# Loads of the stacked query and key parts: block rows outermost instead of blocks outermost

## The chip, the core and the metric

The kernel runs on one core of one Trainium2 chip. The metric is the device time of one execution in microseconds. The core has a TensorE (PE in the profile, with PEld for its weight loads), a VectorE (DVE), a ScalarE (ACT), a GpSimd (POOL), a SyncE (SP) that issues most transfers, and 16 DMA engines that carry them out.

## The reference, cut to what matters

```
h = token_mixer(...)                 # x [64 batch, 256, 64, 2] times generated kernels, h [64, 256 tokens, 256]
h = h + attention(layernorm(h))      # 16 heads of 16; the odd outputs of the rotation are zero,
                                     # so 8 values of each head take part in q . k; causal softmax
h = h + experts(layernorm(h))        # 8 experts, top 2 of each token, capacity, silu
```

Only the middle line is touched. For each batch element (256 tokens) the scores are q . k over 8 values for each of 16 heads. To keep float32 accuracy with bf16 matmuls, q and k are each split into three bf16 parts, and six of the nine products of parts are summed: q0k0, q0k1, q0k2, q1k0, q1k1, q2k0. They are stacked along the contraction of one matmul: 6 x 8 = 48 rows.

## The kernel before, in words

The program has three parts one after the other: `token_mixer`, `attention_and_routing` and `expert_mlps`. The attention part is a software pipeline over 64 batch elements. One step (`step(i, p)` on every engine) does for element p the masked exponentials and the weighted sums, for element p+1 the scores whose maxima are needed ahead of the exponentials, for element p+3 the normalisation, the projections to q, k and v and the split into parts, and for element p-1 the routing. The middle of the stage is a loop of four steps an iteration.

What SP does in a step is written out in one order (lines 555 to 612), and SP takes one after the other, with its waits:

1. Store of split weights (L543, 512 KB), load of the next raw weights (L552, 256 KB), load of x0 for p+4 (L567, 256 KB).
2. When the maxima of p+1 are there (`nT_ready`, last written by VectorE's L970): store of their three parts to memory, two transfers (L573, 12 KB each), wait until they have landed, then load of them back as three more rows of `q_st`, two transfers (L578, 12 KB each). TensorE waits for these ahead of its first matmul of the next step (`max_in`, line 1033; the matmuls are L1043).
3. Store of the routed rows of p-1 (L584, 264 KB).
4. When the parts of p+3 are there (`split_ready`): store of them (L589, 384 KB), wait until they have landed, then twelve loads of the stacks (L606), 768 KB in all. Then the store of base (L612, 256 KB).

TensorE works in its own written order: the projections L1109 are its last matmuls in a step, L1043 the first of the next.

The stacks `q_st` and `k_st` have 128 partitions, two groups g of 64. Of each group 48 partitions hold six blocks of eight rows, one row of a block for each of the eight values of a head; a row is 2048 bf16 values (eight heads by 256 tokens), 4 KB. In `q_st` the blocks are part 0 three times, part 1 twice, part 2 once; in `k_st` they are parts 0, 1, 2, then 0, 1, then 0. One load fills k blocks: (part, k, ahead) in the lists of lines 598 and 599, with k = 3, 2 and 1, so 24, 16 and 8 partitions. `ahead` is 0 where the same part is read k times, and 2 where the next part is read. The loads fill the stacks of element p+3; TensorE needs them in the scores of the step after the next (`stack_in`, line 1085).

A matmul contracts over the 48 rows of both stacks, so all that counts is that row r of `q_st` and row r of `k_st` belong to the same value and the intended pair of parts.

Of the kernel before, what the change touches and what calls it, by code (L numbers as in the profile page):

```python
# [13 lines left out]
B, T, H = 64, 256, 256  # L14
# [6 lines left out]
P = 128  # L21
# [18 lines left out]
def settle(engine, passed):  # L40


    engine.sem_inc(passed, 1)  # L43
# [273 lines left out]
def attention_and_routing(nc, h0, rows, slots, out, parts, maxes, counts, wsrc, wtab, w_qk, w_v, w_o, router, b_qk, b_v, b_o, rope,  # L317
# [21 lines left out]
    with ExitStack() as ctx:  # L339
# [153 lines left out]
        def stages(i, p):  # L493

            if not isinstance(i, int):
                return True, True, True, True
            return 0 <= p < B, 0 <= p + 1 < B, 0 <= p + 3 < B, 0 <= p - 1 < B

        def num(i, p, k=0):

            return i * 4 + (p + k + 1)
# [5 lines left out]
        def first(i, p, k=0):  # L507

            return isinstance(i, int) and p + k < 0
# [6 lines left out]
        def _(sp):  # L516
# [14 lines left out]
            def rows_of(dram, i, p):  # L531
                return dram[bass.ds(i * (4 * T) + p * T, T), :].rearrange("(j q) h -> q j h", j=J)
# [12 lines left out]
            def quarters(i, p):  # L545
                s3, s2, s1, r = stages(i, p)
                if r:
                    sp.wait_ge(wq_low, num(i, p, -1))
                    settle(sp, passed)
                    keep_quarter(i, p)  # L550
                if not isinstance(i, int) or 0 <= p < B - 1:
                    sp.dma_start(wraw[:, (p + 1) % 2], wsrc[bass.ds(i * 4 + p + 1, 1)].rearrange("o q c -> q (o c)"))\  # L552
                      .then_inc(wraw_in[(p + 1) % 2], 16)

            def step(i, p):
                s3, s2, s1, r = stages(i, p)
                n = num(i, p, 3)
                m = (p + 3) % 2
                quarters(i, p)
                if not isinstance(i, int) or p + 4 < B:  # L560

                    if not first(i, p, 2):
                        sp.wait_ge(hb_ready, num(i, p, 2))
                        settle(sp, passed)
                        sp.wait_ge(xn_ready, num(i, p, 2))
                        settle(sp, passed)
                    sp.dma_start(x0[:, p % 2], rows_of(h0, i, p + 4)).then_inc(x_in[p % 2], 16)  # L567
                if s2:

                    sp.wait_ge(nT_ready, num(i, p, 1))  # L570
                    settle(sp, passed)
                    for j in range(J):
                        sp.dma_start(maxes[(p + 1) % 2, :, :, j, :].rearrange("a h t -> h a t"),  # L573
                                     msplit[j * NH:(j + 1) * NH]).then_inc(max_out, 16)
                    sp.wait_ge(max_out, 32 * num(i, p, 1))
                    settle(sp, passed)
                    for g in range(2):
                        sp.dma_start(q_st[64 * g + KS:64 * g + KM, (p + 1) % 4].rearrange("r s t -> r (s t)"),  # L578
                                     maxes[(p + 1) % 2, :, g * SLABS:(g + 1) * SLABS]
                                     .rearrange("a s j t -> a (s j t)")).then_inc(max_in[(p + 1) % 2], 16)  # L580
                if r:
                    sp.wait_ge(slot_ready, num(i, p, -1))
                    settle(sp, passed)
                    sp.dma_start(rows_of(rows, i, p - 1), xa[:, (p - 1) % 2]).then_inc(rows_out[(p - 1) % 2], 16)  # L584
                if s1:

                    sp.wait_ge(split_ready, n)
                    settle(sp, passed)
                    sp.dma_start(parts[m].rearrange("a f t -> f a t"),  # L589
                                 split[:].rearrange("f a x t -> f (a x) t")).then_inc(parts_out, 16)  # L590
                    sp.wait_ge(parts_out, 16 * n)
                    settle(sp, passed)
                    if not first(i, p, -1):

                        sp.wait_ge(e_pe, 6 * num(i, p, -1))
                        settle(sp, passed)
                    for g in range(2):
                        for x, stack, groups in ((0, q_st, ((0, 3, 0), (1, 2, 0), (2, 1, 0))),
                                               (1, k_st, ((0, 3, 2), (0, 2, 2), (0, 1, 2)))):
                            row = 64 * g  # L600
                            for part, k, ahead in groups:

                                src = parts[m, 2 * part + x, 64 * g:64 * g + 64, :]\
                                    .rearrange("(d s) t -> d (s t)", d=HD)
                                src = bass.AP(src.tensor, src.offset, [[ahead * P * T, k], *src.ap])
                                sp.dma_start(stack[row:row + k * HD, (p + 3) % 4]  # L606
                                             .rearrange("r s t -> r (s t)"), src).then_inc(stack_in[m], 16)
                                row += k * HD
                if s3:
                    sp.wait_ge(base_ready, num(i, p))  # L610
                    settle(sp, passed)
                    sp.dma_start(rows_of(out, i, p), base[:, p % 2]).then_inc(base_out[p % 2], 16)  # L612

            pipeline(sp, step)
            sp.wait_ge(rank_read, B)
            sp.dma_start(counts, carry[:]).then_inc(counts_out, 16)
# [1039 lines left out]
```

## Time and profile before

| | |
|---|---|
| Median of 3 runs | 4323.81 us (4312.96 to 4340.12) |
| Profiled execution | 4314.16 us, span 4312.4 us |
| TensorE busy | 3674.2 us, 85% of the span |
| VectorE busy | 2671.5 us, 62% |
| Mean granted TensorE clock, whole span | 0.872 |

A granted clock of 1.00 is 2.4 GHz and 0.50 is 1.2 GHz. The page's strip of 40 slices shows where in the span TensorE is granted less. The view of waits tells who waited for whom in total; the timeline shows instructions in order of time, those that issue a transfer with the time that the issue took (not the transfer); the view of stretches gives for a stretch the busy time of each engine, the granted clock, and how much of the 16 DMA engines was in use.

### The profile page before, as it was taken

To read this page: it belongs to the slowest core of one execution; us is meant where nothing else is said; L and a number is where in the kernel's file an instruction comes from. 1 tells how busy PE (TensorE), PEld (TensorE's weight loads), DVE (VectorE), ACT (ScalarE), POOL (GpSimd) and SP (SyncE) were. 2 spreads that over 40 slices of the span, in tenths; PEclk is the share of its full clock that TensorE was granted. 3 is DMA by queue.
4 is the path that set the end of the run, shared out by engine and by line. 5 is a ranking of instruction groups with operands and counts; after the bars stand their busy time and mean duration, and the time that the engine had idled before them with its cause. 6 is when DMAs were issued, how large, how long until landed. Compare 5 with 4: busy or idle time off the path is not lost. (4 is left out here: it accounts for less than half of the span.)

```text
span 4312.4 us, 81260 instructions
## 1 busy us (share of the span) xinstructions
PE 3674.2 (85%) x26151; PEld 2753.3 (64%) x26280; DVE 2671.5 (62%) x7614; ACT 1106.3 (26%) x1820; POOL 2041.8 (47%) x1888
## 2 busy tenths in 40 slices
PE   3748888878887878888787848999999999999998
PEld 2534554545454544454454527899889889989887
DVE  8956666666666756676666734555555555555554
ACT  4722232222232322222232311121212112121211
POOL 1224344343444444444444435555656565665654
PEclk9878787787787878787888868999999999999999
DMA  2532333343333333333334313332333332332320
GB/s 64 130 100 67 79 83 84 75 83 76 84 80 95 73 88 66 94 79 85 80 83 93 77 42 80 69 59 40 82 80 47 73 84 43 55 65 40 79 50 2
DMA packets 287268, 313.80 MB, mean 73 GB/s; under 512 B 99725, under 2 KB 230768, under 8 KB 284832
## 3 DMA queue, kind: packets, MB, share of 16 engines
q1 hardware_dynamic: 201568, 208.08, 20.2%
q0 software_dynamic: 85440, 102.33, 12.5%
q8 instruction: 153, 2.51, 0.4%
q14 instruction: 107, 0.88, 0.1%
HBM read 433.01 MB, written 148.69 MB: 135 GB/s over the span
## 5 line engine op out<-in xcount | busy, mean ns | idle before, releaser
L1560 PE MATMUL ps_y<-wb,hT 128*128 128x256 f32 x6816 | 834.9, 284 | 0.0
L1560 PEld LDWEIGHTS ps_y<-wb,hT 128*128 128x128 f32 x6816 | 822.2, 192 | 0.1
L1545 PE MATMUL ps_h<-xT_f,wa 128*128 128x512 f32 x3408 | 794.9, 393 | 24.7 <-DMA wa<-split_weights,at 22.1
L911 DVE TENSOR_REDUCE nmax<-psm 128x2 f32<-128x512 f32 (+1 forms) x768 | 510.6, 687 | 488.2 <-PE psm L1097 478.9
L1545 PEld LDWEIGHTS ps_h<-xT_f,wa 128*128 128x128 f32 x3408 | 640.8, 190 | 157.7 <-issue 26.7
L1416 ACT ACTIVATE h_raw<-ps_h 128x512 f32<-128x512 f32 x568 | 339.6, 598 | 1372.2 <-PE ps_h L1545 1372.2
L642 ACT ACTIVATE pt<-pse 128x1024 f32<-128x1024 f32 x384 | 388.9, 1023 | 1166.0 <-PE pse L1048 1164.1
L699 POOL TENSOR_TENSOR rstd<-rstd,halfneg 128x2 f32<-128x2 f32 x128 | 91.3, 713 | 1138.5 <-DVE rstd L801 1138.0
L1397 POOL DMA_INDIRECT out_rows<-ys,tok x284 | 490.7, 1728 | 100.4 <-issue 85.9
L1514 DVE TENSOR_SCALAR ys<-ps_y,gate 128x256 f32<-128x256 f32 x284 | 124.4, 479 | 522.5 <-PE ps_y L1560 522.5
L53 DVE TENSOR_TENSOR hT<-h_raw,hT 128x512 fp32r<-128x512 f32 x568 | 393.4, 693 | 19.6
L1043 PE MATMUL pse<-q_st,k_st 51*128 51x128 bf16 (+1 forms) x2048 | 185.3, 292 | 252.7 <-DMA q_st<-max_parts 252.7
L1093 PE MATMUL psm<-k_st,q_st 48*128 48x128 bf16 (+1 forms) x2048 | 348.0, 280 | 32.4 <-DVE nmax L911 15.2
L48 DVE CAST hT<-h_raw 128x512 fp32r<-128x512 f32 x568 | 243.3, 428 | 176.4 <-ACT h_raw L1416 176.2
L1354 POOL DMA_INDIRECT x<-token_rows,tok x284 | 287.3, 1012 | 86.7 <-issue 84.9
L1348 POOL DMA_INDIRECT wb<-split_weights,at x70 | 69.6, 994 | 467.3 <-PE ps_y L1560 467.3
L753 POOL DMA_INDIRECT expert_slots<-tag,slot x256 | 252.3, 986 | 71.5 <-issue 69.2
L1043 PEld LDWEIGHTS pse<-q_st,k_st 51*128 51x128 bf16 x2048 | 67.1, 104 | 340.8 <-issue 286.1
L1097 PE MATMUL psm<-mask,identb 128*128 128x512 bf16 x767 | 282.6, 368 | 0.0
L1093 PEld LDWEIGHTS psm<-k_st,q_st 48*128 48x128 bf16 x2048 | 130.4, 104 | 201.4 <-issue 132.2
L312 PE MATMUL ps_mix<-gen,c_in 128*128 128x256 f32 x512 | 140.9, 438 | 105.3 <-DVE gen L277 67.9
L1065 PE MATMUL psb<-pt,vaug 128*32 128x256 f32 x2048 | 204.5, 479 | 15.7 <-ACT pt L642 15.7
(197 smaller groups left out, 5282.7 us busy)
## 6 DMA issues: line engine op xcount, KB each, us to landing
split_weights<-wspl SPq DMA_DIRECT2D x64, 512.0 KB, 11.9
split_parts<-split SPq DMA_DIRECT2D x64, 384.0 KB
token_rows<-xa SPq DMA_DIRECT2D x64, 264.0 KB, 2.2
h<-mixed SPq DMA_DIRECT2D x128, 128.0 KB, 2.3
x<-h SPq DMA_DIRECT2D x64, 256.0 KB, 11.0
wraw<-in_wsrc SPq DMA_DIRECT2D x64, 256.0 KB, 11.7
out_rows<-base SPq DMA_DIRECT2D x64, 256.0 KB, 11.8
q_st<-split_parts SPq DMA_DIRECT2D x128, 96.0 KB
```

What stands on the lines that cost most here:

```text
L53: return engine.tensor_tensor(out, x, high_part.bitcast(FP32), ALU.subtract)
L642: nc.scalar.activation(pt[:, k, :], pse[:, k % 2].rearrange("q a t -> q (a t)"), ACT.Exp).then_inc(e_exp, 1)
L753: g_.indirect_dma_start(slots, bass.IndirectOffsetOnAxis(slot[:, q, k, j:j + 1], 0), tag[:, q, j:j + 1], None, bounds_check=ROWS - 1, oob_ ...
L911: v.tensor_reduce(nmax[:, j, g, s0:s0 + ns], psm[:, k % 2].rearrange("q (s t) -> q s t", s=ns), AX.X, ALU.max, negate=True).then_inc(m_red, 1)
L1043: mm(pse[:, k % 2, g, s * w:(s + 1) * w], k_st[rows, p % 4, s0 + s, j * P:(j + 1) * P], q_st[rows, p % 4, s0 + s, T - w:T], start=(s == 0) ...
L1093: mm(psm[:, k % 2, s * w:(s + 1) * w], q_st[rows, (p + 1) % 4, s0 + s, j * P:(j + 1) * P], k_st[rows, (p + 1) % 4, s0 + s, 0:w], start=(s ...
L1097: mm(psm[:, k % 2].rearrange("q (s t) -> q s t", s=ns)[:, :, w - P:w], identb[:], mask[:, 0, 0:ns], start=False, stop=True).then_inc(m_pe, 1)
L1354: g.indirect_dma_start(x[:, q, t, :], None, rows, bass.IndirectOffsetOnAxis(tok[:, k, t:t + 1], 0), bounds_check=N - 1, oob_is_err=False). ...
L1397: g.indirect_dma_start(out, bass.IndirectOffsetOnAxis(tok[:, u, t:t + 1], 0), ys[:, b, t, :], None, bounds_check=N - 1, oob_is_err=False, ...
L1416: nc.scalar.activation(h_raw[:, fb % HB], ps_h[:, fb % HB], ACT.Silu).then_inc(silu_done, 1)
L1545: hmm = mm(ps_h[:, fb % HB], wa[:, a, kc, fb * P:(fb + 1) * P], xT[:, o, kc], start=(kc == k == 0), stop=(kc == KC - 1 and k == 2))
L1560: ymm = mm(ps_y[:, t // 2, t % 2], hT[:, b, a, fb, t * P:(t + 1) * P], wb[:, o, fb], start=(fb == k == 0), stop=(fb == FB - 1 and k == 2))
```

## The change

The source of each of the twelve loads of L606 is described with its dimensions in another order: before, the k blocks are outermost and the eight rows of a block second; now the eight rows are outermost and the k blocks second. The destination is described as before. So the rows of a stack now lie as (value, block) and no longer as (block, value), in `q_st` and in `k_st` alike. The number of transfers, their bytes, the size of a row, and the instructions of all five engines with their order are the same.

```
                                 src = parts[m, 2 * part + x, 64 * g:64 * g + 64, :]\
                                     .rearrange("(d s) t -> d (s t)", d=HD)
-                                src = bass.AP(src.tensor, src.offset, [[ahead * P * T, k], *src.ap])
+                                src = bass.AP(src.tensor, src.offset, [src.ap[0], [ahead * P * T, k], *src.ap[1:]])
                                 sp.dma_start(stack[row:row + k * HD, (p + 3) % 4]
                                              .rearrange("r s t -> r (s t)"), src).then_inc(stack_in[m], 16)
```

## Rows read from the trace of the kernel before

**Rows 1.** Page: the span, and the granted clock in 40 slices (tenths)

```profile
span 4312.4 us, 81260 instructions
PEclk9878787787787878787888868999999999999999
```

**Rows 2.** Stretches, attention and experts: us, engines' busy time, PEclk, DMA share, GB/s

```profile
290.00:2545.00 2255.00, 1855.87 (x14785) 1108.77 (x14915) 1453.07 (x4743) 615.09 (x829) 953.23 (x940) 0.79 0.34 80
2610.00:4300.00 1690.00, 1663.53 (x10784) 1521.54 (x10784) 963.24 (x1910) 339.62 (x568) 988.42 (x766) 0.99 0.31 57
```

**Rows 3.** Waits, whole span: us in total, times, longest

```profile
PE pse L1043 <- DMA q_st<-max_parts: 252.7, 42, 12.6
```

**Rows 4.** L578 (load of the maxima): duration ns, first and last start us

```profile
L578 SPq DMA_DIRECT2D q_st<-max_parts x128: 244/257/271, 324.0 to 2524.4; - x128
```

**Rows 5.** Stretches of single steps and the gaps behind them (PE, PEld, DVE, ACT, POOL)

```profile
999.25:1028.07 28.82, 25.70 (x234) 16.66 (x234) 24.65 (x77) 9.57 (x13) 16.00 (x17) 0.94 0.36 78
1028.07:1037.22 9.15, 0.00 (x0) 0.00 (x1) 1.95 (x5) 0.00 (x0) 8.01 (x8) 0.63 0.15 53
1037.22:1072.46 35.24, 33.87 (x232) 18.72 (x234) 19.75 (x70) 9.71 (x13) 6.67 (x8) 0.66 0.32 77
...
1073.64:1102.25 28.61, 27.11 (x232) 17.70 (x234) 22.87 (x74) 9.52 (x13) 15.26 (x15) 0.88 0.42 90
...
1376.20:1383.80 7.60, 0.00 (x0) 0.00 (x0) 1.93 (x4) 0.00 (x0) 6.39 (x7) 0.66 0.14 49
1383.80:1415.85 32.05, 30.32 (x232) 17.70 (x234) 19.31 (x70) 9.71 (x13) 8.13 (x9) 0.76 0.35 93
```

**Rows 6.** Timeline of PE about two step starts: start us, us, [idle before]

```profile
1026.49 1.58 PE L1109 MATMUL psm<-xT,wqk 128*128 128x256 f32 x12
1037.22 0.61 PE L1043 MATMUL pse<-q_st,k_st 51*128 51x128 bf16 x8 [9.16 <-DMA q_st<-max_parts]
...
1073.64 0.40 PE L1043 MATMUL pse<-q_st,k_st 51*128 51x128 bf16 x8 [1.17 <-DMA q_st<-max_parts]
```

**Rows 7.** Timeline of SP's issues in three steps: start us, us

```profile
1009.93 1.95 SPq L606 DMA_DIRECT2D q_st<-split_parts  x3
...
1016.07 1.90 SPq L606 DMA_DIRECT2D k_st<-split_parts  x3
...
1024.47 3.86 SPq L573 DMA_DIRECT2D max_parts<-msplit  x2
1035.12 0.57 SPq L578 DMA_DIRECT2D q_st<-max_parts  x2
...
1067.41 0.80 SPq L573 DMA_DIRECT2D max_parts<-msplit  x2
1071.52 0.57 SPq L578 DMA_DIRECT2D q_st<-max_parts  x2
...
2043.46 0.80 SPq L573 DMA_DIRECT2D max_parts<-msplit  x2
2045.40 0.57 SPq L578 DMA_DIRECT2D q_st<-max_parts  x2
```

**Rows 8.** Timeline of DVE, the last part of the maxima

```profile
1021.99 0.28 DVE L970 TENSOR_TENSOR msplit<-mrest,msplit 32x128 bf16<-32x128 f32 x1
```

**Rows 9.** Page, DMA issues: count, KB each, median us from issue to landing

```profile
token_rows<-xa SPq DMA_DIRECT2D x64, 264.0 KB, 2.2
x<-h SPq DMA_DIRECT2D x64, 256.0 KB, 11.0
q_st<-split_parts SPq DMA_DIRECT2D x128, 96.0 KB
```

**Rows 10.** Stretches of 2 us in the gap that starts at 1028.07

```profile
1028.00:1030.00 2.00, 0.07 (x1) 0.00 (x0) 1.99 (x5) 0.00 (x0) 1.13 (x2) 1.00 0.20 69
1030.00:1032.00 2.00, 0.00 (x0) 0.00 (x0) 0.03 (x1) 0.00 (x0) 1.88 (x2) 0.61 0.17 62
```

**Rows 11.** L606, the loads of the query stack: issue ns min/median/max

```profile
L606 SPq DMA_DIRECT2D q_st<-split_parts x384: 418/622/874, 291.4 to 2472.4; - x192
```

More of the change, by code:

```diff
@@ L604, in step @@
                                     .rearrange("(d s) t -> d (s t)", d=HD)
-                                src = bass.AP(src.tensor, src.offset, [[ahead * P * T, k], *src.ap])
+                                src = bass.AP(src.tensor, src.offset, [src.ap[0], [ahead * P * T, k], *src.ap[1:]])
                                 sp.dma_start(stack[row:row + k * HD, (p + 3) % 4]
```

## The prediction, written before the changed kernel had run

> **What bounds the kernel now.** The strip of the page comes first [rows 1]: TensorE is granted 7 or 8 tenths of its clock through the first half of the span and 9 through the second. The view of stretches gives the two parts apart [rows 2]: 0.79 at 82% busy in attention (1855.87 of 2255.00 us), 0.99 at 98% busy in the experts. The experts are TensorE at full clock and the change doesn't touch them, nor the mixer. What is to be had lies in attention, in its idle time and in its clock.
>
> The waits say what the idle time is for [rows 3]: TensorE stands 252.7 us, in 42 gaps, for the load of the maxima, the first thing a step needs. The starts of that load give the mean step [rows 4]: 2524.4 - 324.0 = 2200.4 us over 63 steps, 34.9 us each. Single steps, cut at TensorE's first L1043 and last L1109 [rows 6], show a pattern of two [rows 5]. A step of 28.82 us at clock 0.94 is followed by a gap of 9.15 us; the next one takes 35.24 us at clock 0.66 and has next to no gap behind it (1.17 us); the one after is short again (28.61 us, clock 0.88). The same further on: a gap of 7.60 us, then a step of 32.05 us at 0.76. Both kinds have 232 to 234 matmuls. So the gap is paid twice: while TensorE stands, the granted clock falls to 0.61 [rows 10] and then 0.50, and the next step runs its matmuls slower (0.61 us against 0.40 for the same L1043 group [rows 6]). The slow step is long enough for the maxima to come in time, so the step behind it starts without a gap, short and hot, and runs into the next gap.
>
> Why does the load come late behind a short step? VectorE has the maxima ready at 1021.99 + 0.28 = 1022.27 [rows 8], 5.8 us ahead of TensorE's end (1028.07). SP's rows [rows 7]: their store is issued at 1024.47, and the issue of the two takes 3.86 us where it takes 0.80 in the other steps shown; the load behind it can only be issued at 1035.12, 10.65 us after the store. At 2043.46 the same took 1.94 us, at 1067.41 4.11 us. From the load's issue to TensorE's first matmul it is 2.1 us both times (1035.12 to 1037.22, 1071.52 to 1073.64). So some 7 to 9 us go into 24 KB, that is, into what stands ahead of it in the DMA engines. That is the twelve stack loads, issued from 1009.93 to 1017.97, and what comes after them. Compare [rows 9]: 264 KB that are stored ahead of the stack loads land in 2.2 us, 256 KB of x issued after them in 11.0 us. And the engines aren't all busy in that time: in the gap the DMA share is 0.20 and 0.17 [rows 10], 3.2 and 2.7 of 16 engines. A few engines have a queue, and a transfer is there only when its slowest piece is.
>
> **The change, part by part.** The bytes, the transfers, SP's order and every engine's instructions stay. Two things can move: how a load is dealt out over the 16 engines, and how long SP takes to issue it.
>
> *The deal.* I take it that a load goes to as many engines as its outermost dimension has entries in common on both sides, in equal runs. Before that is 3 for the 24-row loads, 2 for the 16-row ones and 8 for the 8-row ones; there are four of each. The busiest two engines then get 8 + 8 + 1 = 17 rows, times 4 = 68 rows of 4 KB, 272 KB of the 768; five engines get 4 rows and eight none. Now it is 8 for all: 3 + 2 + 1 = 6 rows, times 4 = 24 rows, 96 KB on each of eight. The rows fit the first: with the 2.7 to 3.2 busy engines at 62 to 69 GB/s, one moves 22 GB/s, so 4 KB takes 0.19 us, and 68 rows at least 13 us; with the loads spread over 16 engines 48 KB each would be gone in 2 to 3 us and nothing behind them would take 11 us. The Trainium skill, DMA: Bandwidth & Descriptors, section on why a DMA increments its semaphore by 16, states this deal: the slowest dimension that isn't 1 of each side counts, and the largest number up to 16 that divides both is the number of engines, the lowest-numbered ones. The same page's rules for kernel authors say that transfers to two partition halves both spray over all 16 engines; by that one nothing would change here (a rival below). The busy share of the gap speaks for the first.
>
> *What it does to the wait.* On the slowest engine the store of the maxima stands behind 272 KB of stack rows and a sixteenth of 1280 KB of other transfers (base 256, split weights 512, raw weights 256, x 256), 80 KB: 352 KB, from 1009.93 to the landing shortly ahead of 1035.12, 25.2 us. With 96 + 80 = 176 KB the same pace makes it 12.6 us, to 1022.5, and the store is issued at 1022.3 at the earliest. So it meets next to no queue: store to load 1.94 us, or 4.11 as at 1067.41 where no stack row can be in the way; load to TensorE 2.1 us. TensorE could start at 1022.4 + 1.9 + 2.1 = 1026.4, or at 1028.6, against its own end at 1028.07. The gap goes to 0, or to about 0.5 us in the worse case; I take 0.2 on average. The late issue of the store (1024.47 instead of 1022.3) goes with the queue, if it comes of it; if it stays, 2 us are added to both and the gap is 0.4 to 2.7 us.
>
> *What it does to the clock.* Without the gap the step behind is one that starts at clock 1.00 and not 0.50. Short steps behind a full-clock end take 28.82 and 28.61 us. Of the clock at a gap of 1.17 us the rows show no fall (1.00 before, step at 0.88 after, 28.61 us). I add 0.3 us a step for the rare fall that remains: one in 15 steps at 3.2 to 6.4 us (32.05 or 35.24 against 28.82).
>
> *The issue.* L606 takes 418 to 874 ns, median 622 [rows 11]; 12 are 8.0 us. Nothing shows the new shape's issue. Bounds: all twelve at 418 or at 874 ns, 5.0 or 10.5 us, so -3.0 or +2.5 us. I take no change. It is hidden: from the last stack load to SP's need at 1022.3 there are 4.3 us for three issues of about 0.6. At +2.5 us the store would be issued 0.5 us later, still nothing to little.
>
> *The stacks themselves* are needed a step and more after their load, so an earlier landing brings nothing by itself. Their rows are permuted alike, so the matmuls are as before.
>
> **The sum.** New step 28.7 + 0.2 + 0.3 = 29.2 us against 34.9: 5.7 us less, times 63 steps 359 us; I take off 9 us for the first and last steps, in which parts of the pipeline don't run, and get 350. The profiled execution took 4314 us (its span is 4312.4), so 3964 us. It lies 10 us under the median of the runs, so I say 3968. Next bound: in the short step VectorE is busy 24.65 of 28.82 us and TensorE 25.70; neither leaves room to be much shorter.
>
> Bounds: a step of 28.6 us without gap or fall gives 6.3 x 63 = 397 us, 3917 us. A step just behind the change's worst, 28.7 + 1.6 (late store) + 0.6, gives 30.9 and 252 us, 4062 us.
>
> **The rivals.**
> *The gap goes, the clock still swings.* Steps would go in turn at 28.7 and about 33.6 us (between 32.05 and 35.24), with no gap: 31.2 on average, plus 0.2, so 3.5 x 63 = 220 us less, 4094 us. For it: TensorE is only 89% busy in the short step (25.70 of 28.82), and that step's clock is 0.94, so it dips even there. Against it: in the dips of those steps it comes back by itself, and a step start with a gap of 1.17 us kept it. 14%.
> *Nothing changes*, because the loads were spread anyhow and the queue has another cause, say the repeated reading of the same rows (three times part 0), which stays. Then 4314 to 4324 us. Against it the 3 busy engines of the gap. 8%.
> *Slower: the new shape piles up.* If the deal isn't by the common count but the 8 against 24 or 16 makes the load go to one engine, that one has 192 rows: at 25.2 us for 352 KB (0.29 us a row) 55 us, at 0.19 us a row 36 us, in every step. The step becomes as long as that queue plus the maxima's way, 40 to 59 us: 320 to 1500 us more, 4640 us at the cheap end. It decides from the point where the busiest engine has more than its 68 rows. A dearer issue would have the same sign only beyond some 1.5 us for each, above anything in the rows. 4%.
> *The main case*: 74%, 3905 to 4065 us.
>
> **How the numbers follow.** Predicted is the main case's 3968 us. The range reaches up over the swinging clock, which is taken in, and leaves out no change and slower (12%) and some of the main case's edges: 3900 to 4115 us. About 1%, 43 us, is what can be told from no change; faster by more than that is the main case and the first rival, 0.88; within 1%, 0.08; slower, 0.04.
>
> **What would show it.** Right: the wait of L1043 for the maxima falls from 252.7 us to under 30; the starts of L578 lie 29 to 30 us apart on average; the clock of the attention part goes from 0.79 to 0.9 or more, with no step at 0.66 behind another; x lands in 3 to 5 us instead of 11.0; L573 to L578 takes 2 to 4 us in all steps. Wrong in the deal: the landing of x stays at 11 us. Wrong in the clock: gaps gone, but steps of 32 to 35 us remain. Wrong in the issue: L606 takes over 0.9 us. A new bound would show as TensorE waiting in a step's middle for VectorE or ScalarE, above the 3.1 us a step that it does now (28.82 - 25.70).

## The result, and the profile after

The changed kernel takes 4124.65 us in the median of 4 runs (4103.0 to 4136.13), against 4319.33 us for the kernel before in 4 runs (4312.96 to 4340.12). The ratio is 0.9535, with a 95% interval of 0.9478 to 0.9593: faster by 4.7%, where 8% was forecast. The median lies 10 us above the upper end of the forecast range. The profiled execution took 4135.4 us.

The page's granted clock in 40 slices (to set beside [rows 1]; the span is 4133.6 us):

```profile
PEclk9968887878888788878978879999999999999999
```

The view of stretches for attention and experts, and then for single steps and the gaps behind them (columns: length, busy PE, PEld, DVE, ACT, POOL, granted clock, DMA share, GB/s; [rows 2] and [rows 5]):

```profile
290.00:2370.00 2080.00, 1819.89 (x14790) 1100.30 (x14919) 1459.23 (x4750) 614.36 (x829) 956.73 (x943) 0.83 0.37 87
2440.00:4130.00 1690.00, 1656.16 (x10748) 1515.25 (x10746) 957.57 (x1895) 336.58 (x563) 986.36 (x763) 0.99 0.31 57
...
1129.60:1158.10 28.50, 25.54 (x233) 16.25 (x234) 24.21 (x77) 9.56 (x13) 15.63 (x17) 0.94 0.42 87
1158.10:1162.45 4.35, 0.00 (x0) 0.00 (x0) 2.09 (x5) 0.00 (x0) 3.46 (x4) 1.00 0.20 65
1162.45:1193.75 31.30, 29.78 (x234) 17.54 (x238) 19.34 (x70) 9.72 (x13) 11.34 (x12) 0.78 0.43 93
...
1222.55:1225.40 2.85, 0.02 (x2) 0.03 (x4) 1.89 (x4) 0.00 (x0) 1.92 (x3) 0.88 0.18 60
1225.40:1260.20 34.80, 33.44 (x236) 18.57 (x240) 19.70 (x70) 9.72 (x13) 12.61 (x13) 0.67 0.32 86
```

All of the gain is in attention; the experts' row is as before. In attention TensorE's idle time fell from 399 to 260 us (2255.00 - 1855.87 and 2080.00 - 1819.89) and its busy time by 36 us only. The pattern of two is still there, only with smaller gaps: 28.50 us, a gap of 4.35 (9.15 before), then a slow step of 31.30 us at clock 0.78. Even the gap of 2.85 us is followed by a step of 34.80 us at 0.67. Waits (us in total, times, longest) and the two sources of L578 and L606 (ns, first and last start; [rows 3, 4, 11]), and the landing times of the page ([rows 9]):

```profile
PE pse L1043 <- DMA q_st<-max_parts: 107.6, 37, 7.3
PEld pse L1043 <- DMA q_st<-max_parts: 18.2, 4, 6.5
...
L578 SPq DMA_DIRECT2D q_st<-max_parts x128: 247/255/271, 322.8 to 2345.3; - x128
...
L606 SPq DMA_DIRECT2D q_st<-split_parts x384: 454/657/1007, 293.5 to 2302.9; - x192
...
x<-h SPq DMA_DIRECT2D x64, 256.0 KB, 6.5
```

The mean step is (2345.3 - 322.8) / 63 = 32.1 us: 2.8 us less than the 34.9 of before, where 5.7 less were forecast. 63 times 2.83 is 178 us, and the spans differ by 178.8 (4312.4 - 4133.6). The deal over more engines shows in x, which lands in 6.5 us instead of 11.0, but not in the 3 to 5 forecast. SP's issues in the step that starts at 1129.60 (start us, us; [rows 7]):

```profile
1152.61 1.26 SPq L573 DMA_DIRECT2D max_parts<-msplit  x2
1160.12 0.57 SPq L578 DMA_DIRECT2D q_st<-max_parts  x2
```

The store is issued 23.0 us into the step, as forecast, and its issue takes 1.26 us instead of 3.86. But from it to the load behind it are still 7.51 us (10.65 in the step of rows 7), where 1.94 to 4.11 were forecast. This step is one of the worse ones: over the whole part the mean from store to load fell from 6.5 to 4.3 us, and 29 of 62 steps are above 4.11. A queue is still there.

### The profile page after: what moved, and what is told of

It is laid out like the page before. It is cut to its first block and busy times, and to the rows that moved or that the text cites. A ratio compares the mean times of both kernels' runs of the same rounds, so it can differ in the third digit from the quotient of the medians.

```text
span 4133.6 us, 81260 instructions
## 1 busy us (share of the span) xinstructions
PE 3640.6 (88%) x26151; PEld 2746.7 (66%) x26280; DVE 2674.4 (65%) x7614; ACT 1105.1 (27%) x1820; POOL 2041.3 (49%) x1888
## 5 line engine op out<-in xcount | busy, mean ns | idle before, releaser
L1093 PE MATMUL psm<-k_st,q_st 48*128 48x128 bf16 (+1 forms) x2048 | 341.1, 275 | 27.9 <-DVE nmax L911 16.9
L753 POOL DMA_INDIRECT expert_slots<-tag,slot x256 | 252.4, 986 | 71.4 <-issue 69.1
L1043 PE MATMUL pse<-q_st,k_st 51*128 51x128 bf16 (+1 forms) x2048 | 177.2, 281 | 115.7 <-DMA q_st<-max_parts 107.6
L1048 PE MATMUL pse<-mask,identb 128*128 128x256 bf16 (+1 forms) x640 | 178.0, 349 | 28.1 <-issue 27.4
```

The source lines that it names most:

```text
L753: g_.indirect_dma_start(slots, bass.IndirectOffsetOnAxis(slot[:, q, k, j:j + 1], 0), tag[:, q, j:j + 1], None, bounds_check=ROWS - 1, oob_ ...
L1093: mm(psm[:, k % 2, s * w:(s + 1) * w], q_st[rows, (p + 1) % 4, s0 + s, j * P:(j + 1) * P], k_st[rows, (p + 1) % 4, s0 + s, 0:w], start=(s ...
```

## The experiments

A common measure serves for the length of the attention part: from the first to the last start of the loads of the query stack, which covers 63 steps. It is 2472.4 - 291.4 = 2181.0 us before and 2302.9 - 293.5 = 2009.4 us after. The waits are those of TensorE's L1043 (its number shifts in some kernels) for the load of the maxima. Kernels sent together ran on one chip; different groups on different chips, so ratios to the kernel before on the same chip are what is compared, and three profiles of the changed kernel show how much a profile varies (waits 107.6, 67.7 and 111.1 us; part 2009.4, 1971.2 and 1994.6 us).

| kernel | ratio to before (95%) | waits us | x lands us | part us |
|---|---|---|---|---|
| before | 1 | 252.7 | 11.0 | 2181.0 |
| changed | 0.9535 (0.9478 to 0.9593) | 107.6 | 6.5 | 2009.4 |
| changed, with the second group | 0.9573 (0.9508 to 0.9637) | 67.7 | 5.6 | 1971.2 |
| changed, with the fourth group | 0.9639 (0.9602 to 0.9675) | 111.1 | 6.2 | 1994.6 |
| only 24-row loads changed | 0.9770 (0.9707 to 0.9832) | 125.5 | 8.5 | 2051.1 |
| only 16-row loads changed | 0.9678 (0.9635 to 0.9722) | 121.3 | 7.0 | 2021.6 |
| before, no scatters | one profile | 87.7 | 7.3 | 1980.6 |
| changed, no scatters | one profile | 22.5 | 3.9 | 1858.9 |
| changed, two of four scatters | one profile | 32.9 | 4.5 | 1851.8 |
| changed, plain transfers for scatters | one profile | 71.1 | 6.0 | 2013.9 |
| changed, scatters later | 0.9732 (0.9707 to 0.9758) | 100.2 | 6.7 | 2005.6 |
| changed, scatters earlier | 0.9590 (0.9548 to 0.9633) | 60.5 | 6.1 | 2025.9 |
| changed, distinct source rows | one profile | 82.0 | 5.9 | 1956.4 |
| changed, maxima not reloaded | 0.9192 (0.9156 to 0.9227) | none | 6.0 | 1766.5 |
| before, maxima by ScalarE | 0.9894 (0.9848 to 0.9940) | 185.9 | 10.9 | 2131.4 |
| changed, maxima by ScalarE | 0.9439 (0.9374 to 0.9504) | 65.4 | 5.7 | 1931.8 |
| the same, with the fourth group | 0.9478 (0.9455 to 0.9501) | 85.4 | 6.3 | 1925.8 |
| the same, scatters earlier | 0.9548 (0.9508 to 0.9588) | 40.8 | 6.2 | 2000.7 |

### First group: the deal, the scatters, the ring

Half of the change by itself, for the 24-row loads or for the 16-row loads:

```
+                                if k == 3:      # and k == 2 in the other kernel
                                     src = bass.AP(..., [src.ap[0], [ahead * P * T, k], *src.ap[1:]])
+                                else:
+                                    src = bass.AP(..., [[ahead * P * T, k], *src.ap])
```

> Only the 24-row loads have the eight rows outermost; the 16-row loads stay as before. If the busiest engine's rows count (theory Q, the queue), that engine has 3 + 8 + 1 = 12 rows in each of four groups, 48, against 68 before and 24 after, so the time should lie between the two kernels: by rows saved 20 of 44, some 85 to 110 us of the 195 us gain, about 4220 us. If instead it is only the reading of a row three times in a row that hurt (rival R, three copies of one row were read by three engines at once), this run alone should bring most of the gain, below 4160 us, since the threefold reading is in these loads.

> Only the 16-row loads have the eight rows outermost. Theory Q: the busiest engines have 8 + 2 + 1 = 11 rows four times, 44, and there are three of them instead of two: gain about as for the other half, 90 to 120 us, about 4215 us. Rival R: little gain, above 4270 us, since the threefold reading stays as it was.

Both halves gain, and each less than the whole: 2.3% and 3.2%. With the busiest engines at 68, 48, 44 and 24 rows (by the deal that the prediction assumed) x lands in 11.0, 8.5, 7.0 and 5.6 to 6.5 us, in that order. That speaks for the queue on the busiest engines and against the threefold reading as the cause, which lies in the 24-row loads alone and gave the smaller part. The expected 4220 and 4215 us were for a chip on which the kernel before takes 4319 us; here it took 4266.1, and the two took 4171.28 and 4132.53. That is 94.8 us less, where 85 to 110 were expected, and 133.6 us less, where 90 to 120 were. The larger gain goes with more rows taken off (24 of 44 against 20), but not in strict proportion: the 16-row half by itself brings two thirds or more of the whole.

The scatters are the routing's: in each step GpSimd writes 4 times 128 slot numbers of 4 bytes to memory by index (L753), at 10 to 15 us into a short step, when the stack rows begin to move.

```
-                    for j in range(J):
-                        for k in range(TOPK):
-                            g_.indirect_dma_start(slots, ... slot[:, q, k, j:j + 1] ..., tag[:, q, j:j + 1], ...)
+                    pool.sem_inc(scattered[q], 64)
```

> The changed kernel without the routing's four scatters of 128 slot numbers in each step (the slots stay zero, so the experts gather no rows and their part can't be compared); only the attention part is read. Theory S: what stretches the 192 stack rows from some 5 us to 14 us is that they share the engines with the scatters. Then x lands in 3 to 4 us instead of 6.5, the waits of L1043 for the maxima fall from 107.6 us to under 40, and the mean step from 32.1 to about 30 us. Rival M (the memory or the stack side is slow by itself): the landing of x stays above 6 us, the waits near 100 us and the step near 32 us.

Measured: waits 22.5 us in 15 gaps, x in 3.9 us, mean step (1858.9 / 63) 29.5 us. This is theory S on every count, and close to the step that the prediction had (29.2). The waits, the whole of attention, and SP's issues in a short step:

```profile
PE pse L1038 <- DMA q_st<-max_parts: 22.5, 15, 4.2
...
290.00:2200.00 1910.00, 1727.63 (x14836) 1036.91 (x14834) 1482.36 (x4716) 611.05 (x822) 707.39 (x691) 0.89 0.30 94
...
1119.24 0.81 SPq L573 DMA_DIRECT2D max_parts<-msplit  x2
1122.06 0.57 SPq L578 DMA_DIRECT2D q_st<-max_parts  x2
```

From the store to the load are 2.82 us, against 7.51 with the scatters in the step above; the mean over the part is 2.6 us, against 4.3.

The maxima through ScalarE's ring: the block of L573 to L578, with its waits, is taken out of SP's step and stands word for word at the end of ScalarE's, behind the copy of the split weights.

```
-                if s2:                                   # SP, between L567 and L584
-                    sp.wait_ge(nT_ready, num(i, p, 1)) ... sp.dma_start(maxes ...) ... sp.dma_start(q_st ...)
+                if s2:                                   # ScalarE, behind its last line
+                    act.wait_ge(nT_ready, num(i, p, 1)) ... act.dma_start(maxes ...) ... act.dma_start(q_st ...)
```

> The changed kernel, with the maxima's store, the wait for it and their load back issued by ScalarE instead of SyncE, so that they go through another ring of the same 16 engines. Theory Q: what they wait for is their own ring's backlog; in another ring they pass it, store to load takes 2 to 3 us in every step, TensorE's waits for the maxima fall from 107.6 us to under 30, and if the clock's fall comes of those gaps (theory G), the steps become 28.7 to 29.5 us and the kernel about 3960 to 4000 us. Rival C (the clock swings without gaps too): waits gone but steps of 32 to 35 us remain in turn, 4060 us or so. Rival to Q (the engines themselves are full, whatever the ring): waits stay near 100 us and the time within 1% of the changed kernel's 4125 us.

The time is the lowest of a whole computation here (0.9439), but by less than theory Q expected: waits 65.4 us, not under 30. ScalarE is not late with the store: it is issued 0.1 us after VectorE's L970 in the mean. From store to load are 3.9 us in the mean, where the three profiles of the changed kernel have 4.0 to 4.4, so this profile doesn't show that much was passed. SP, which no longer stands in that wait, may have a share in the gain; that was not separated.

### Second group: the clock, the place of the scatters, repeated rows

> The changed kernel once more, beside the next three on one chip, as their measure. 0.953 times the kernel before, within 1%; waits of L1043 for the maxima near 108 us, landing of x near 6.5 us.

It gave 0.9573, with waits of only 67.7 us: a profile of this kernel has that much play.

In the next, L573 to L578 are left out, three rows of `q_st` are loaded once with a constant at the start, and TensorE waits for `nT_ready` where it waited for the load:

```
                     if k == 0:
-                        pe.wait_ge(max_in[p % 2], 32 * pairs(i, p, 0))
+                        pe.wait_ge(nT_ready, num(i, p))
```

> The changed kernel without the maxima's store, the wait for it and their load back: their rows of the query stack hold a constant instead, loaded once (what is left out is the subtraction of each row's maximum; the maxima are still computed). TensorE has nothing to wait for at a step's start. Theory G (the granted clock falls because of the gaps, so the forecast's 28.7 us a step holds without them): mean step 28.5 to 29.2 us, attention's clock 0.93 or more, time 0.915 to 0.925 of before. Rival C (the clock also falls inside the steps without a gap, so short steps were a favourable sample): mean step 29.3 to 30.5 us with steps of over 30 us among them, time 0.93 to 0.945.

0.9192, and a mean step of 1766.5 / 63 = 28.0 us, below even what theory G expected. The attention part and four steps in a row, each with the gap behind it:

```profile
290.00:2120.00 1830.00, 1666.79 (x14911) 1047.39 (x14910) 1480.10 (x4748) 609.05 (x829) 957.70 (x943) 0.93 0.39 97
...
1015.34:1045.05 29.71, 27.36 (x235) 17.55 (x235) 24.33 (x77) 9.52 (x13) 16.19 (x17) 0.89 0.43 100
1045.05:1073.00 27.95, 25.71 (x236) 16.56 (x236) 23.40 (x75) 9.52 (x13) 14.87 (x15) 0.94 0.44 100
1073.00:1102.45 29.45, 25.86 (x235) 16.27 (x234) 24.93 (x80) 9.52 (x13) 16.02 (x17) 0.94 0.37 96
1102.45:1128.15 25.70, 24.61 (x234) 15.26 (x236) 20.55 (x71) 9.52 (x13) 13.91 (x14) 1.00 0.41 110
```

Cut from the first L1043 to the last L1109, as in [rows 5], the part has 61 steps; none is below 0.88 and none longer than 29.8 us. With the same instructions TensorE is busy 1666.79 us in the part, against 1819.89 in the changed kernel: 153 us of the changed kernel's time are the slower clock, and the rest of the 243 us between the two parts is standing. So the gaps do pull the clock down, and without them it stays up. The same cut over the other kernels says how. In the kernel before 29 of 61 steps are at a clock under 0.80, in the changed one 26, and every one of these has a gap of over 1 us ahead of it. How long the gap was counts for less. In the kernel before, 30 steps stand behind gaps of 4 us and more (7.6 us in the mean) and take 33.5 us; in the changed one, 22 stand behind gaps of 2 us and more (3.8 us) and take 32.3. Steps behind less than 1 us take 28.7 and 28.6 us. The change made the gaps shorter but left nearly as many slow steps, and so it won back 36 us of busy time, where taking the gaps away wins another 153. (This kernel also frees SP and the engines of four small transfers a step.)

The scatters later, behind hb (L713) in the next step, in GpSimd's idle time:

```
+                if not isinstance(i, int) or 0 <= p - 2 < B:
+                    scatter(i, p)                       # the four scatters, for element p - 2
                 if s3:
                     rsqrt(1, var2, rstd2, num(i, p))
```

> The changed kernel with GpSimd's four scatters of slot numbers issued some 6 us later in the step, after it has made hb, where it was idle for 10 us; nothing is left out. Theory S (the scatters stretch the stack rows): most stack rows are through before the scatters start, x lands in 4 to 6 us, waits for the maxima fall from 108 us to 40 to 70, time 0.93 to 0.945 of before. Rival: the scatters now meet the store of the maxima and x, and stretch these by as much; waits stay at 90 us and more and the time at 0.95.

The rival holds: waits 100.2 us, x in 6.7, and at 0.9732 it is slower than the changed kernel on the same chip. The transfer rates agree that the scatters now meet the later transfers: in the last 4 us of the stack loads' issue the engines move 82 GB/s in the mean, against 49 in the changed kernel, and 4 to 8 us behind it 162 against 204.

Distinct rows for the query stack:

```
-(0, q_st, ((0, 3, 0), (1, 2, 0), (2, 1, 0)))
+(0, q_st, ((0, 3, 2), (1, 2, 2), (2, 1, 0)))
```

> The changed kernel with the query stack's loads reading three (or two) different parts, as the key stack's do, instead of one part three (or two) times (so the query stack holds other parts than it should). Theory S: no difference, waits for the maxima 95 to 120 us, landing of x 6 to 7 us. Rival R (repeated reading of a row is slow): waits under 70 us and x in under 5.5 us.

Waits 82.0 us and x in 5.9: both between the three profiles of the changed kernel (67.7 to 111.1, 5.6 to 6.5). Its waits lie below the 95 expected, but so do those of the changed kernel beside it; repeated rows are no cause that can be seen.

### Third group: both causes in the kernel before, and two more places

The scatters left out by the same edit as above, in the kernel before:

> The kernel before without the routing's four scatters of 128 slot numbers a step (only the attention part is read). Theory Q and S together: the scatters stretch the queue, the deal over few engines makes it. Without scatters the busiest engine's 68 rows still take 11 us and more after 1010, so the gaps shrink but stay: waits of L1043 for the maxima 60 to 150 us (252.7 before, 22.5 without scatters in the new order), x lands in 6 to 9 us. If the deal doesn't matter without scatters (rival), waits and landing are as in the changed kernel without them, below 35 us and near 3.9 us.

Waits 87.7 us, x in 7.3. With the earlier profiles this makes a square of four profiles: waits 252.7 with old order and scatters, 107.6 with new order and scatters, 87.7 with old order and none, 22.5 with neither. Each cause by itself takes away 145 and 165 us, both together 230. (The four are not all from one chip, and the changed kernel's own waits vary from 67.7 to 111.1 us.) The deal counts without scatters too.

The views of stretches say what the engines do while the stack rows go. Here are the last 6 us before the last stack load's issue is over, in one step each of the kernel before, the changed one, and the same two without scatters:

```profile
1012.00:1018.00 6.00, 4.76 (x58) 2.29 (x56) 5.16 (x14) 1.62 (x2) 3.92 (x4) 1.00 0.51 34
1142.00:1148.00 6.00, 4.75 (x56) 2.29 (x56) 5.13 (x15) 1.62 (x2) 3.92 (x5) 1.00 0.53 62
1008.00:1014.00 6.00, 4.85 (x51) 2.17 (x50) 4.85 (x15) 2.06 (x4) 0.89 (x1) 0.74 0.22 74
1109.00:1115.00 6.00, 4.64 (x57) 2.36 (x58) 5.38 (x18) 1.82 (x3) 0.27 (x1) 1.00 0.34 103
```

Over 40 to 47 steps each (500 to 1900 us) the means are 7.3 busy engines (16 times the DMA share) moving 36 GB/s, 7.8 moving 50, 3.6 moving 73, and 5.4 moving 100. Without scatters the new order does spread the rows over more engines, at about 20 GB/s for a busy one, and 100 GB/s is what SP issues (768 KB in 8.0 us), so hardly any queue builds up. With scatters the engines are busier and move less, 5 to 6 GB/s for a busy one, and the new order gains only 1.4 times in rate, where the rows on the busiest engine fell 2.8 times (68 to 24).

The maxima through ScalarE's ring by the same edit as above, in the kernel before:

> The kernel before with the maxima's store and load issued by ScalarE, through another ring. Theory Q: they pass the backlog of SyncE's ring on the two busy engines, so most of the gain comes without the new order: waits of L1043 for the maxima under 120 us, time 0.95 to 0.97 of before. Rival: the engine serves the rings in turn and a row in work takes about as long as it does, so a part of the wait stays; and the stack rows of the busiest engines now end only after the next step's start, so that TensorE waits for the stacks (L1093 for k_st) instead, time above 0.975.

Only 1.1% faster, waits 185.9 us. TensorE's wait for the stacks did not come (6.6 us, once). Of the two mechanisms in the rival the first is what was seen. In the steps with a gap the time from store to load fell from 10.2 to 6.1 us in the mean, but the time from the load to TensorE rose from 2.2 to 4.5: the load now goes out while stack rows are still on their way, and is slower itself. Another ring on engines that have a long queue in their first ring helps little.

The scatters earlier, straight behind the split:

```
+                if r: ...                               # the four scatters, for element p - 1
                 if s3:
                     pool.wait_ge(x2_ready, num(i, p))   # base
```

> The changed kernel with GpSimd's four scatters some 2.5 us earlier in the step, straight behind the split and ahead of base and of the split weights; nothing is left out. Theory S: they overlap less with the stack rows, all else as it was: waits for the maxima 60 to 95 us instead of 81 to 126 us, time 0.94 to 0.955 of before, at or a little below the changed kernel's 0.953 to 0.957. Rival: the place of the scatters doesn't matter as long as they are in the step; 0.955 to 0.96.

And this together with the maxima in ScalarE's ring:

> Both: maxima through ScalarE's ring, and the scatters 2.5 us earlier. If both help by themselves, 0.93 to 0.943 of before (0.944 with the ring alone), waits for the maxima under 60 us.

Both got the waits down (60.5 and 40.8 us) and neither the time (0.9590 and 0.9548). The other waits of the first say where it went:

```profile
PE psa L1133 <- DVE y L902: 49.2, 28, 2.8
...
PE psm L1093 <- DVE nmax L911: 47.5, 43, 4.5
```

In the changed kernel the last is 16.9 us in 42 times and the one for y isn't there; now TensorE waits for VectorE in the step's middle. VectorE is busy 1556.69 us in the stretch from 290 to 2370, where it was 1459.23 in the changed kernel. The gain was given back there. That VectorE is slower because the scatters now run beside other work of its own is likely from the order of the work, but no run tries it.

### Fourth group: what in the scatters, and a direct comparison

Two of the four scatters left out, with the waits on their count halved:

```
-                        for k in range(TOPK):
+                        for k in range(1):
                             g_.indirect_dma_start(
```

> The changed kernel with two of the four scatters of slot numbers a step (those of each token's second expert are left out; only the attention part is read). If the stack rows are stretched in proportion to the scatters in flight, the waits of L1043 for the maxima lie half way between 22.5 us (none) and 68 to 108 us (four): 40 to 70 us, and x lands in 4.5 to 5.5 us. If it is their mere presence, waits stay at 68 us or more.

Plain transfers in the scatters' place:

```
-                            g_.indirect_dma_start(slots, ... slot[:, q, k, j:j + 1] ..., tag[:, q, j:j + 1], ...)
+                            g_.dma_start(scratch[bass.ds(i * 2048 + (p - 1) * 512 + (2 * j + k) * P, P), :],
+                                         tag[:, q, j:j + 1]).then_inc(scattered[q], 16)
```

> The changed kernel with the four scatters replaced by four plain transfers from GpSimd of the same 128 values of 4 bytes to neighbouring places of a table of its own (the experts get no rows; only the attention part is read). If any small transfers in GpSimd's ring hold the rows up, waits for the maxima 60 us or more and x lands in 5.5 us or more, as with the scatters. If it is the scattered, indirect writes, it is as without them: waits under 40 us, x in under 4.5 us.

With two scatters it is nearly as without (waits 32.9 us, x in 4.5, part 1851.8): below proportion, so neither expectation holds. With four plain transfers of the same size it is as with the scatters (71.1 us, 6.0, 2013.9). So it isn't the index that costs; small transfers from GpSimd of 128 values of 4 bytes do, and between two and four a step the effect sets in (one profile each). These runs do not separate what such a transfer does on the DMA engines from what GpSimd does to make it.

The changed kernel, and the edit of the maxima in ScalarE's ring, side by side:

> The changed kernel, as the measure for the run beside it: 0.953 to 0.957 of before.

> The changed kernel with the maxima's store and load through ScalarE's ring, on the same chip as the changed kernel. 0.944 of before, so 1% below the changed kernel (30 to 60 us). If the earlier difference was the chip's, within 0.3% of it.

On one chip, 0.9478 (0.9455 to 0.9501) against 0.9639 (0.9602 to 0.9675), 4078.88 against 4140.7 us. The changed kernel came out a little above its expected 0.953 to 0.957. The new order with the maxima in ScalarE's ring beats both the kernel before and the changed one. The time shows it; its waits (65.4 and 85.4 us) lie within or near the play of the changed kernel's (67.7 to 111.1).

## Why the prediction was wrong in size and right in kind

**What bounds the kernel: held.** The gap behind the short step, the clock that falls with it and the slow step behind it were the thing to gain from, and the gain came from there. Of the 2.8 us a step, 2.2 are less standing and 0.6 less busy time. The standing was somewhat larger than the 252.7 us that the prediction names: in five more gaps, 39.0 us, the weight load is the instruction that waits.

**The deal: held as far as it can be seen.** Without scatters 5.4 engines are busy in place of 3.6 while the rows go. Landing times fall in the order of the rows on the busiest engine (11.0, 8.5, 7.0, 6.5 us), with scatters and without (7.3 to 3.9 us). No view names the engine of a packet, so the counts 68 and 24 themselves remain an inference. By the rule of the Trainium skill, DMA: Bandwidth & Descriptors, section on why a DMA increments its semaphore by 16, 3 and 2 engines become 8, and the traces agree in direction and order. The page's other rule is of two transfers to disjoint partition halves, which spray over all 16 engines. Applied to these loads of 24, 16 and 8 partitions, as the prediction's rival did, it would have left the time as it was, and the time fell by 4.7%.

**The queue behind which the maxima stand: the step that failed.** The prediction took one pace for the queue, 25.2 us for 352 KB on the slowest engine, and applied it to 176 KB: done at 1022.5, before the store. It took that pace as a property of the engine. But in a part of the 25.2 us the rows crawl because of the small transfers from GpSimd beside them, and this part shrinks far less than the rows on each engine do: in those microseconds the new order moves 50 GB/s in place of 36, while without the transfers from GpSimd it is 100. The mean wait stayed at (107.6 + 18.2) / 63 = 2.0 us a step (the 18.2 us are four more gaps, in which the weight load is the one that waits) where 0.2 was forecast. The rows already spoke of it: at the end of the queue 4 KB took 0.19 us on an engine, and over the whole 352 KB 0.29; the prediction noted both and scaled the second without asking what made the difference. Leaving out the scatters gives the forecast nearly: 29.5 us a step against 29.2.

**The clock: the mechanism held, its term missed with the gap.** 0.3 us a step was put down for rare falls, one step in 15. Since gaps of up to 7.3 us remained, the clock kept falling, in 26 of 61 steps, and a step behind a gap of 2 to 4 us was 3.4 us longer, where one behind a gap of over 6 us had been 4.6 us longer in the kernel before. Without any gap the part's clock is 0.93 and the step 28.0 us, better than the 28.7 that the prediction took from two short steps. Of the 2.9 us a step by which the forecast of 29.2 missed the measured 32.1, 1.8 are the gaps; the 1.1 that are left are put down to the clock. The first rival (the clock swings without gaps) gave 4094 us and lies nearer to the measured 4124.65 than the main case, but for another reason: it had no gaps, and there were.

**The issue: held.** L606 takes 657 ns in the median against 622, 0.4 us for the twelve, hidden. (Twelve at 622 ns are 7.5 us; the prediction's 8.0 is the time from the first issue to the last, with what lies between them.)

**The stacks' slack: overstated, without effect.** They were said to be needed a step and more after their load. From the first of them (1009.93) to TensorE's next step (1037.22) it is 27 us, less than one step of before. TensorE waited for them once in each kernel looked at, for 1.4 to 6.6 us.

**The range** reached to 4115 us. Its upper part was made from a clock that swings without gaps; a queue that shrinks by half only, with gaps left and the clock still falling behind them, wasn't among the cases.

## What to carry to other kernels

Where a small transfer with a waiter stands behind large loads, look at how the outermost dimensions of these loads are dealt over the engines: 3 or 2 blocks outermost hold a load to few engines, and swapping two dimensions of the source is free. But do not scale a queue's time by its rows alone: ask what else is in flight on those engines, and take the pace at the end of the queue, where it is alone, and the pace in its middle as two different prices. A gap on TensorE is paid again in the next step's clock, and half the gap cost three quarters as much here (3.7 us of slower step for 3.8 us of gap, 4.7 for 7.6). So half of the gap removed brings less than half: the waits for the maxima fell by 57% (291.7 to 125.8 us, with those of the weight loads), and that brought 172 of the 414.5 us that the kernel without the maxima's transfers gained in this part.

## What the runs showed of the hardware that was not expected

Four transfers a step of 128 values of 4 bytes (0.5 KB each) from GpSimd cost the attention part 112 to 150 us of 1971.2 to 2009.4 (single profiles; on the chips used the kernel before differs by up to 53 us). While they are under way a busy DMA engine moves 5 to 6 GB/s, and about 20 without them; plain or indexed makes no difference, two instead of four cost nearly nothing (part 1851.8 against 1858.9 us). What makes it so, on the DMA engines or in GpSimd, remains open.

Another ring passes the queue of the first only in part. In the kernel before, the waits fell from 252.7 to 185.9 us, in the changed one from 111.1 to 85.4 on the same chip, which is within the play of its profiles. The Trainium skill, DMA: Bandwidth & Descriptors, section on queues, rings and completion order, has an engine serve its rings in turn, packet by packet. By that, the small transfers wait for their turns and not for the whole backlog. The trace of the kernel before agrees in part: store to load got shorter (10.2 to 6.1 us in steps with a gap), but the load itself took 4.5 us to TensorE instead of 2.2. What they still wait for no run shows.

A gap of 2.85 us of TensorE was followed by a step at a mean granted clock of 0.67 (34.80 us), one of 4.35 us by a step at 0.78, while steps without a gap in the kernel that doesn't reload the maxima stayed at 0.88 to 1.00.
